# In the slot where the value product ends, its last third goes ahead of that slot's scores

## The diff under test

In the first and the last attention (those with `m`), a slot that has step 3 now issues that step's matmuls ahead of the slot's scores or unit product and of its transposes. All other steps stay behind them, and the middle attention (`m is None`) keeps its order. The program of the other engines and the waits are the same.

```diff
@@ -749,6 +749,10 @@
 
             def slot(i, n, first, units, tail):
                 item = None if tail else a.back(i, n, units, tail)
+                steps = a.group_steps(i, n, first, tail)
+                for j, g, step in steps:
+                    if m is not None and step == 3:
+                        V(pe, j, g, step)
                 if item:
                     old = None
                     k = n - a.ring
@@ -799,8 +803,9 @@
                     for c in range(a.chunks):
                         last = pe.transpose(PS[:, bank, c * P:(c + 1) * P], s.prob[:, k % 4, c * P:(c + 1) * P], ident)
                     last.then_inc(s.turned, 1)
-                for j, g, step in a.group_steps(i, n, first, tail):
-                    V(pe, j, g, step)
+                for j, g, step in steps:
+                    if m is None or step != 3:
+                        V(pe, j, g, step)
 
             repeat(pe, a, slot)
```

## The program it belongs to

```python
# layer 0 (x0): keys and values from ctx, 512 per batch
q = rope(layernorm(x) @ wq); k = rope(ctx @ wk); v = ctx @ wv
attn = softmax(q @ k.T / sqrt(128) + mask)
x = x + tanh(g_xattn[0]) * (attn @ v) @ wo
...
# layer 3 (x3): keys and values from ctx and x, 512 + 256 per batch
q = rms_norm(x @ Wq) * q_norm_w; k = rms_norm(concat(ctx, x) @ Wk) * k_norm_w
x = x + tanh(g_xattn[3]) * (softmax(q @ k.T / sqrt(128)) @ v) @ Wo
```

## The kernel as it stood

| | before |
|---|---|
| time, median of 3 runs | 1558.26 us (1557.97 to 1559.53) |
| profiled execution: time, span | 1561.94 us, 1560.1 us |
| TensorE busy | 1344.1 us (86%) |
| TensorE idle before L849 until L1204 is done | 14.8 us |
| VectorE busy | 1109.5 us (71%) |
| ScalarE busy | 694.3 us (45%) |
| GpSimd busy | 729.6 us (47%) |
| TensorE busy in 200 to 300, 300 to 400, 400 to 500 us (first attention) | 96.18, 95.78, 94.53 us |
| TensorE busy in 1100 to 1200, 1200 to 1300, 1300 to 1400 us (second big attention) | 95.74, 95.61, 95.17 us |

### Its profile

How to read it: one execution, slowest core, us unless ns; L and a number is a source line. 1 busy time by engine, 2 the same in 40 slices (tenths; PEclk the granted TensorE clock), 3 DMA queues, 4 the chain that set the end, 5 groups by cost and what they waited for, 6 DMA issues and landing times.

```text
span 1560.1 us, 24244 instructions
## 1 busy us (share of the span) xinstructions
PE 1344.1 (86%) x7178; PEld 684.7 (44%) x7178; DVE 1109.5 (71%) x2138; ACT 694.3 (45%) x1695; POOL 729.6 (47%) x967
## 2 busy tenths in 40 slices
PE   4988899999999656678778999979999999999868
PEld 2444344444443313345555444434444444444344
DVE  4544788888888685788988433357877877877754
ACT  3221444444443232556667353345545545554321
POOL 2322767776775330034414332155756766756400
PEclk9999899999999866789999999989999999999989
DMA  6010577566665603100002000037775776777830
GB/s 244 14 54 0 102 149 147 119 140 147 143 125 115 146 7 145 71 1 1 1 1 109 27 27 27 1 75 142 142 167 123 150 162 128 155 152 135 145 61 28
DMA packets 380014, 149.31 MB, mean 96 GB/s; under 512 B 352121, under 2 KB 353785, under 8 KB 379442
## 3 DMA queue, kind: packets, MB, share of 16 engines
q1 hardware_dynamic: 378466, 147.96, 42.8%
q10 hardware_dynamic: 1488, 0.59, 0.1%
HBM read 63.58 MB, written 1.05 MB: 41 GB/s over the span
## 4 chain that ended last, share of the span: by engine, by line
PE 59%; DVE 20%; issue 10%; ACT 5%; POOL 4%; DMA 1%; DVEq 0%; ACTq 0%; POOLq 0%
PE PS L632 13%; PE PS L634 12%; PE PS L633 12%; PE PS L834 8%; PE PS L849 6%; DVE arena L1670 3%; DVE arena L1686 3%; PE PS L649 2%; PE PS L855 2%; POOL arena L1362 1%; PE PS L680 1%; DVE arena L1695 1%; POOL arena L1440 1%; PE PS L788 1%; DVE arena L1551 1%
## 5 line engine op out<-in xcount | busy, mean ns | idle before, releaser
L632 PE MATMUL PS<-arena 128*128 128x512 f16 (+6 forms) x1164 | 435.2, 376 | 67.5 <-DVE arena L1826 16.0
L633 PE MATMUL PS<-arena 128*128 128x512 f16 (+6 forms) x1164 | 434.4, 375 | 0.0
L634 PE MATMUL PS<-arena 128*128 128x512 f16 (+6 forms) x1164 | 434.3, 375 | 0.0
L1686 DVE SCALAR_TENSOR_TENSOR arena<-arena 128x512 f16<-128x512 f32 (+1 forms) x256 | 282.3, 1103 | 21.5 <-POOL arena L1440 19.8
L1435 POOL TENSOR_TENSOR arena<-arena 128x1 f32<-128x1 f32 x320 | 137.0, 428 | 254.6 <-DVE arena L1679 253.9
L1216 ACT ACTIVATE arena<-PS,arena 128x768 f32<-128x768 f32 (+1 forms) x192 | 159.1, 829 | 191.5 <-DVE arena L1670 124.9
L834 PE MATMUL PS<-arena 128*128 128x512 f16 x960 | 238.8, 381 | 6.2 <-DMA arena<-arena 5.0
L1362 POOL TENSOR_TENSOR arena<-arena 128x512 f16<-128x512 f32 (+2 forms) x144 | 184.4, 1291 | 77.3 <-ACT arena L1120 41.9
L632 PEld LDWEIGHTS PS<-arena 128*128 128x128 f16 (+3 forms) x1164 | 116.8, 100 | 219.6 <-issue 65.1
L1670 DVE TENSOR_REDUCE arena<-PS 128x1 f32<-128x768 f32 (+1 forms) x192 | 165.2, 861 | 62.2 <-PE PS L634 61.3
L1440 POOL TENSOR_SCALAR arena<-arena 128x512 f16<-128x512 f32 (+1 forms) x256 | 207.2, 809 | 0.1
(11 more groups left out here) (200 smaller groups left out, 1835.4 us busy)
## 6 DMA issues: line engine op xcount, KB each, us to landing
arena<-x_wq SPq DMA_DIRECT2D x16, 1024.0 KB, 6.0
arena<-x_wo SPq DMA_DIRECT2D x16, 1024.0 KB, 6.3
arena<-ctx SPq DMA_DIRECT2D x2, 2048.0 KB, 10.0
arena<-x_wk SPq DMA_DIRECT2D x2, 2048.0 KB, 12.3
arena<-x_wv SPq DMA_DIRECT2D x2, 2048.0 KB, 17.1
arena<-arena SPq DMA_TRANSPOSE x256, 3.7
arena<-f_up SPq DMA_DIRECT2D x1, 4096.0 KB, 13.7
arena<-f_down SPq DMA_DIRECT2D x1, 4096.0 KB, 22.9
```

The costliest lines, as they stand in the source:

```text
L632: pe.matmul(ps, lh, rh, start=first, stop=False)
L633: pe.matmul(ps, lh, rl, start=False, stop=False)
L634: return pe.matmul(ps, ll, rh, start=False, stop=last)
L1686: dve.scalar_tensor_tensor(out=m.split[:, k % 4, 1, :], in0=s.prob[:, prob_ring(a, k), :], scalar=inv[:, k % 4:k % 4 + 1], in1=m.split[:, ...
```

## Expected

TensorE was taken to bound both big attentions, idling 13.5 us of 300 in each. From 1558.3 us, 13 us of cost less 5 us of gain gave 1566 us, range 1557 to 1573.

## Measured

New time over old: 1.0086, so slower.

| | before | after |
|---|---|---|
| time, median (lowest to highest) | 1558.12 us (1557.66 to 1559.53), 4 runs | 1571.51 us (1571.24 to 1574.17), 4 runs |
| ratio, 95% interval | | 1.0086 (1.0072 to 1.0099) |
| profiled execution: time, span | 1561.94 us, 1560.1 us | 1571.51 us, 1569.7 us |
| TensorE busy | 1344.1 us | 1339.4 us |

A forecast was written before the change was run, and what follows sets the result against it.

The forecast's parts named there:

- 13 us of cost: Last attention: TensorE starting 1.3 us later seven times, 9 us, plus later scores ahead of units fourteen times, 4 us.
- The main cause: Last attention, slot 0: late scores delay the maximum and L1551 behind it, so TensorE starts 1.3 us later, seven times: 9 us.
- The gain of 5 us before the output product: Wait of L849 for ScalarE's copy L1204 shortens: seven bodies at 0.5 us, 3.5 us, plus 2 us in first and last bodies.
- The first body and the last two: Part of the gain before the output product: the first and last bodies win perhaps 2 us more.
- The cost two slots ahead of a unit: Last attention: later scores push the exponential that releases the unit's product by some 0.3 us, fourteen times: 4 us.

## Review

### Why the prediction was right on the side and the range, and which steps missed

Forecast were 1566 us in a range of 1557 to 1573 and slower; measured are 1571.5 us (the kernel before 1558.1). The sum was 13 us of cost less 5 us of gain. The main cause of the loss was foreseen; the gain did not exist, and part of the cost was put in wrong slots. The net loss was forecast as 8 us and came out as 13.4; the range held by 1.5 us. Below, a group is the four tiles that share one output product, an interval is the time from the start of one group's last output product to the next one's and holds one slot with step 3, and a body has four of them. These starts are read from one profiled execution of each kernel.

**The main cause: the scores of slot 0 in the last attention are late, and the chain of VectorE, GpSimd and ScalarE that starts with their maximum has no slack.** After the last query unit of a body, VectorE has run out of work and waits for the scores of slot 0: 2.66 us before the change, 3.95 us after, more by the 1.29 us of the six value matmuls moved ahead. From that maximum to the unit product in slot 7 the chain of maximum, exponential, reciprocal, GpSimd's scaling, low half and the next exponential takes 17.80 us before and 17.79 us after. In its first 4.5 us VectorE works without a gap (busy 4.52 of 4.52 us in both traces), in the next 12.5 us GpSimd does (12.52 of 12.52). So the 1.3 us stay, in each of seven bodies: with the new order in slot 0 of the last attention alone the kernel took 0.58% more (0.37 to 0.80%), 9.0 us, and the 30 intervals of that attention up to its last group but one took 9.3 us more. The forecast for this term was 9 us, by 1.3 us a body.

**One link of that step was too narrow.** The forecast put the loss on the unit's scaling, which stands behind the maximum on VectorE and releases the scores of slot 1. That wait was real (1.21 us after the change). But with the scaling moved ahead of the maximum only 4.5 of the 9.1 us that slot 0 costs came back by the starts of the groups. With ScalarE's copy of the value product also moved ahead, so that TensorE passed slots 0 and 1 without a wait, nothing more came back: TensorE then waited 0.15 and 0.45 us for exponentials in slots 3 and 4. The swap on VectorE helped since it shortens the chain from 17.8 to 17.2 us; a body became 0.59 us shorter (59.04 to 58.45 us). On the kernel before, where it delays the maximum, it cost 1.7 us in the groups and nothing measurable in the whole (ratio 0.9998, 0.9984 to 1.0011). That GpSimd sets the pace in the longer part of the chain is read from the traces of five kernels (12.92 to 12.94 us from its first instruction to slot 7's unit in each); no run made its work shorter. The Trainium skill, page "PSUM — Partial Sum Buffer", section "Engine vs sequencer instructions", says that the queues of ScalarE, VectorE and GpSimd are strictly first in, first out. The trace agrees: before the change the scaling ran at 1201.04, after the maximum of 0.96 us, though its input from GpSimd was there at 1200.41.

**The gain of 5 us before the output product: missed.** It was to come from the first attention, where the earlier value product would release ScalarE's copy earlier. Its groups took 0.9 us more, not 5 less, and with the last attention changed alone the kernel lost as much as with both (0.95%, 0.76 to 1.13%). The first body and the last two gave 0.2 us together where 2 were expected. Two things eat the rest. In slot 15 the copy stands on ScalarE behind the copy of a unit's transposes, which come last on TensorE; the value matmuls used to cover that time, and without them a new wait of 0.62 us appears (interval 11.01 to 11.59 us; with ScalarE's order swapped 10.93 us). In slot 0 the wait does vanish (interval 11.87 to 10.82 us), and it is lost again in the next interval (11.86 to 12.53 us). With the new order in slot 0 of the first attention alone, the intervals were 11.22 and 12.52 us: the next one grew although nothing was changed in it, and the body stayed at 45.53 us. After the change TensorE stands twice in that next interval:

```profile
300.22 1.02 PE L839 MATMUL PS<-arena 128*128 128x512 f16 x4 [0.36 <-DMA arena<-arena]
...
305.94 1.90 PE L854 MATMUL PS<-arena 128*128 x8 [1.02 <-ACT arena L1209]
```

The first wait, for the DMA that brings the transposed probabilities, is new in this interval; the second was 0.90 us before. TensorE came there earlier, its suppliers by less. What sets their time was not isolated; VectorE, busy 86 to 89% there and waited for by ScalarE's exponentials, is a likely limit.

**The cost two slots ahead of a unit, 4 us in slots 5 and 10: mis-sized.** Slot 5 cost nothing of its own: with slot 0 of the last attention alone changed, the interval with slot 5 was 15.09 us, as in the changed kernel. The maximum came later by 0.25 us there, but VectorE would have waited for the previous exponential anyway. Slot 10 cost 0.16 us and slot 15 0.10 us a body, 1.7 us together.

**The last body, left out of the cost: 2.8 us missed.** It has no units, TensorE already waited 0.91 and 0.78 us for an exponential there, and the late scores in slots 10 and 15 made these waits 1.80 and 1.90 us long: the intervals grew from 11.46 to 12.44 us and from 12.22 to 14.03 us. With that body left in the old order they went back to 11.46 and 12.29 us.

By the starts of the groups the last attention then adds up: 9.1 us for slot 0 and what follows from it, 1.7 us for slots 10 and 15 in the bodies with units, 2.8 us for them in the last body, 13.6 us in all. With the 0.9 us of the first attention that is 14.5 us, against 13.4 us (11.2 to 15.4) measured for the kernel. The forecast of 13 us of cost is so near by luck: 2.3 us too much on the slots ahead of a unit and the missing 2.8 us of the last body nearly cancel. What put the sum too low is the gain of 5 us.

### What to carry to other kernels

Before moving work ahead of something on the busiest engine, find the engine that will be starved by it: here TensorE was 95% busy, but the time of a third of each body was set by a chain of small operations on three other engines that begins when VectorE gets its first scores after a pause. Measure such a chain from its first instruction to the place where it releases the busy engine, in both traces. Here its length was the same in both: the delay of its start was lost in full, and removing TensorE's waits in between won nothing; only taking an operation out of the chain did. Look inside it for an engine that never pauses, even if its mean busy share is low: GpSimd was busy 62 to 67% of each 100 us from 1100 to 1400 us and 100% of some 12.5 us in each of the bodies read. And an earlier product is worth nothing while its consumer stands in its own queue behind something that did not become earlier.

### What was unexpected on the hardware

How exactly the attentions repeat: from kernel to kernel an interval with unchanged order differs by some 0.05 us, while whole times of one kernel spread by up to 7 us. Much of the spread lies outside them: what is left of the span without the groups of both attentions was 786.8 to 792.5 us in the eight profiled executions. The granted clock differs there: behind the last attention it was 0.88 before the change (from 1490 us) and 0.92 after (from 1502 us).

The low half of the probabilities on VectorE took 1.01 us when GpSimd was idle and 1.90 us when it began 0.07 us after a GpSimd product of 1.16 us (changed kernel, with VectorE's scaling and ScalarE's copy both moved ahead):

```profile
1204.96 1.01 DVE L1694 SCALAR_TENSOR_TENSOR arena<-arena 128x768 f16<-128x768 f32 x1
...
1209.39 1.16 POOL L1367 TENSOR_TENSOR arena<-arena 128x512 f16<-128x512 f32 x1
1209.46 1.90 DVE L1694 SCALAR_TENSOR_TENSOR arena<-arena 128x768 f16<-128x768 f32 x1
1210.51 0.91 POOL L1440 TENSOR_TENSOR arena<-arena 128x1 f32<-128x1 f32 x1
```

The Trainium skill, page "SBUF — State Buffer", section "🔬 SBUF: two separate sides", describes a port pair that VectorE operations with two inputs in SBUF and GpSimd operations take in turn, one instruction at a time. These rows agree in kind: 0.89 us more, most of the 1.09 us that GpSimd's product still had to run. The other way round, the one-column product that GpSimd began at 1210.51 us, beside VectorE's low half, took 0.91 us; at 1208.36 us, alone, it took 0.19. So the chain that bounds slots 0 to 7 holds the time of both engines, and part of GpSimd's busy time in it can be waiting for VectorE.
